# A spectral layer's forward column transform in four 64 by 64 tiles of TensorE, six steps a layer

**Profile.** How to read it: one execution, slowest core, us unless ns; L and a number is a source line. 1 busy time by engine, 2 the same in 40 slices (tenths; PEclk the granted TensorE clock), 3 DMA queues, 4 the chain that set the end, 5 groups by cost and what they waited for, 6 DMA issues and landing times.

```text
span 662.9 us, 28505 instructions; the slowest of 8 cores (651.2 to 662.9 us)
## 1 busy us (share of the span) xinstructions
PE 559.9 (84%) x13517; PEld 422.4 (64%) x13517; DVE 270.3 (41%) x431; ACT 265.7 (40%) x402; POOL 251.1 (38%) x141
## 2 busy tenths in 40 slices
PE   5378596989889798999887999888889999987994
PEld 2137594867679587768876777888577742233563
DVE  4279854303284520237362023637211100068547
ACT  0366320253572124448211434731134467742542
POOL 2286824345580624657060665626000000035001
PEclk8597799899999979999898999989899999978987
DMA  3500002310000131000014100000510000000000
GB/s 90 148 21 2 18 31 64 100 44 4 5 7 3 47 116 45 4 4 8 3 27 137 44 4 4 9 3 23 161 62 5 4 3 0 1 0 1 0 1 16
DMA packets 7353, 21.04 MB, mean 32 GB/s; under 512 B 1028, under 2 KB 2436, under 8 KB 7076
## 3 DMA queue, kind: packets, MB, share of 16 engines
q1 hardware_dynamic: 6788, 18.39, 9.1%
q10 hardware_dynamic: 384, 0.82, 0.5%
q0 software_dynamic: 64, 0.00, 0.1%
HBM read 12.40 MB, written 0.26 MB: 19 GB/s over the span
## 4 chain that ended last, share of the span: by engine, by line
PE 63%; DVE 11%; POOL 8%; issue 6%; DMA 6%; ACT 2%; SPq 2%; ACTq 0%; DVEq 0%; POOLq 0%
PE ps L910 20%; PE ps L940 9%; PE ps L873 8%; PE ps L919 7%; POOL modes L279 6%; PE ps L982 5%; PE ps L853 4%; DMA arena<-x 3%; DMA modes<-modes 3%; PE ps L968 2%; PE ps L896 2%; DVE arena L1078 2%; DVE modes L279 2%; ACT arena L1043 2%; PE ps L371 1%
## 5 line engine op out<-in xcount | busy, mean ns | idle before, releaser
L279 POOL TENSOR_TENSOR modes<-arena 128x1024 f32<-128x1024 f32 x56 | 133.1, 2412 | 81.2 <-ACT arena L1043 43.9
L910 PE MATMUL ps<-arena,modes 128*32 128x128 f32 x4096 | 130.2, 284 | 14.7 <-DMA modes<-modes 13.0
L910 PEld LDWEIGHTS ps<-arena,modes 128*32 128x32 f32 x4096 | 114.5, 114 | 35.0 <-DMA modes<-modes 16.5
L1154 DVE COPY arena<-ps 128x512 f32<-128x512 f32 x64 | 44.3, 692 | 180.3 <-PE ps L910 110.4
L853 PE MATMUL ps<-arena 128*64 128x80 f32 x2048 | 82.0, 245 | 26.9 <-DVE arena L1078 26.5
L853 PEld LDWEIGHTS ps<-arena 128*64 128x64 f32 x2048 | 79.1, 148 | 31.1 <-DVE arena L1078 21.6
L940 PEld LDWEIGHTS ps<-arena 64*64 64x64 f32 x4096 | 76.5, 135 | 33.6 <-issue 32.5
L1043 ACT ACTIVATE arena<-ps,arena 128x1024 f32<-128x1024 f32 x64 | 70.4, 1115 | 62.3 <-PE ps L940 62.3
L1078 DVE STREAM_TRANSPOSE arena<-modes 128x1024 f32<-128x1024 f32 x64 | 75.1, 1219 | 49.7 <-ACT arena L1043 38.2
L1038 ACT ACTIVATE arena<-ps 128x512 f32<-128x512 f32 x64 | 38.3, 598 | 135.4 <-PE ps L910 135.4
L940 PE MATMUL ps<-arena 64*64 64x64 f32 x4096 | 78.0, 219 | 9.9 <-issue 9.7
(11 more groups left out here) (139 smaller groups left out, 479.7 us busy)
## 6 DMA issues: line engine op xcount, KB each, us to landing
modes<-modes SPq DMA_DIRECT2D x56, 100.0 KB
arena<-sw SPq DMA_DIRECT2D x8, 640.0 KB, 4.7
arena<-x SPq DMA_DIRECT2D x5, 512.0 KB
arena<-tail_w SPq DMA_DIRECT2D x1, 1804.5 KB, 9.9
modes<-sw SPq DMA_DIRECT2D x4, 320.0 KB, 3.9
modes<-modes ACTq DMA_DIRECT2D x8, 100.0 KB
arena<-cwb SPq DMA_DIRECT2D x4, 64.5 KB, 1.9
arena<-x SPq DMA_DIRECT2D x1, 256.0 KB, 23.0
```

Of the source, the lines that this page charges most:

```text
L279: ops.tensor_tensor(halves[e % 6].rearrange("p (h w) -> p h w", w=32), src[:, 0], src[:, 1], ALU.subtract if odd else ALU.add).then_inc(do ...
L910: m = mm(bank(Z_RING[n % 2])[32 * part:32 * part + 32, 128 * c:128 * c + 128], V[qd][:, c0:c0 + 32], back_h[:, 128 * part:128 * part + 128 ...
L1154: nc.vector.tensor_copy(dst, src).then_inc(z_dve, 1)
```

**Old kernel.**

- time, median of 3 runs: 664.07 us (661.41 to 670.96)
- profiled execution: 664.72 us
- its slowest core's span: 662.9 us
- busy PE / PEld / DVE / ACT / POOL: 84 / 64 / 41 / 40 / 38%
- chain: PE, DVE, POOL, issue, DMA: 63, 11, 8, 6, 6%
- column transform, PE, line 873: 54.0 us busy, 1280 records, 7.6% of the chain
- its eviction, DVE, line 1130: 22.4 us, 48 of 480 ns
- spreads, POOL, line 294: 2040 ns (arena), 1892 ns (modes), each 128x1024

**Computes.**

```python
M1 = M2 = 20
def _spectral_conv(x, w):
    x_ft = jnp.fft.rfft2(x, norm='ortho')
    out = jnp.einsum('bixy,ioxy->boxy', x_ft[:, :, :M1, :M2], w.astype(x_ft.dtype))
    out_ft = jnp.zeros((B, w.shape[1], H, W // 2 + 1), dtype=x_ft.dtype)
    out_ft = out_ft.at[:, :, :M1, :M2].set(out)
    return jnp.fft.irfft2(out_ft, s=(H, W), norm='ortho')
...
for sw, cw, cb in ((sw0, cw0, cb0), (sw1, cw1, cb1), (sw2, cw2, cb2), (sw3, cw3, cb3)):
    x1 = _spectral_conv(x, sw)
    x2 = jnp.einsum('bchw,oc->bohw', x, cw) + cb[None, :, None, None]
    x = _gelu(x1 + x2)
```

**Patch.** The column transform is done in 64 by 64 tiles: partitions 0 to 63 and 64 to 127 of Y are each multiplied with their own 40 columns of the table, into two neighbouring banks, one for each kind of image. A step takes eight channel pairs in place of four, so there are six steps in a layer. The ring is two pairs of banks, and the eviction reads both banks of a pair, interleaving the two kinds on the way. The mixing's ring of banks moves, and the waits are counted in the new steps: the spreads into the memory of Y wait for step 5 of 6, where they waited for 9 or 10 of 12.

```diff
-    over_h = np.zeros((2, HW, 4 * KR))
-    h6 = over_h.reshape(2, HW, 2, 2, MODES, 2)
+    over_h = np.zeros((2, HW, 2, 2, MODES))
...
-        h6[i, :, 0, 0, :, i], h6[i, :, 0, 1, :, i] = cos, -sin
-        h6[i, :, 1, 0, :, i], h6[i, :, 1, 1, :, i] = sin, cos
+        over_h[i, :, 0, 0], over_h[i, :, 0, 1] = cos, -sin
+        over_h[i, :, 1, 0], over_h[i, :, 1, 1] = sin, cos
...
-        Y_RING, F2_RING, S_RING, Z_RING = (2, 3, 6, 7), (4, 5, 1, 7), (0, 2, 3, 6), (2, 3)
+        Y_RING, F2_RING, S_RING, Z_RING = (2, 3, 6, 7), (4, 0), (2, 3, 6, 7), (2, 3)
...
                 for n in (5, 6, 8, 9):
-                    pool.wait_ge(f2_ps, l * 12 + (9 if n < 7 else 10))
+                    pool.wait_ge(f2_ps, l * 6 + 5)
                     spread(n)
...
-                sp.wait_ge(f2_ps, l * 12 + 12)
+                sp.wait_ge(f2_ps, l * 6 + 6)
                 sp.dma_start(stage_last[0:64, :], t["sw"][l, 256:320]).then_inc(staged[2], 16)
...
-                for n in range(12):
-                    tt, k = divmod(n, 4)
+                for n in range(6):
+                    tt, k = divmod(n, 2)
                     M = 128 if tt < 2 else 64
                     if tt == 0:
 
-                        pe.wait_ge(y_sb, l * 32 + 24 + 2 * (k + 1))
-                    if n >= 4:
-
-                        pe.wait_ge(f2_sb, l * 12 + n - 3)
-                    for c in range(4):
+                        pe.wait_ge(y_sb, l * 32 + 24 + 4 * (k + 1))
+                    if n >= 2:
+
+                        pe.wait_ge(f2_sb, l * 6 + n - 1)
+                    for c in range(8):
                         for ri in range(2):
                             for p in range(0, M, 64):
-                                c0 = ((4 * k + c) * 2 + ri) * MODES * G + tt * 128 + p
-                                m = mm(bank(F2_RING[n % 4])[p:p + 64, 2 * KR * c:2 * KR * c + 2 * KR], Y[:, c0:c0 + 64],
-                                       over_h[:, 2 * KR * ri:2 * KR * ri + 2 * KR], start=ri == 0, stop=ri == 1)
+                                c0 = ((8 * k + c) * 2 + ri) * MODES * G + tt * 128 + p
+                                for i in range(2):
+                                    rows = slice(64 * i, 64 * i + 64)
+                                    m = mm(bank(F2_RING[n % 2] + i)[p:p + 64, KR * c:KR * c + KR], Y[rows, c0:c0 + 64],
+                                           over_h[rows, KR * ri:KR * ri + KR], start=ri == 0, stop=ri == 1)
                     m.then_inc(f2_ps, 1)
...
-                act.wait_ge(f2_ps, l * 12 + 10)
+                act.wait_ge(f2_ps, l * 6 + 5)
                 spread(7, by_act=True)
...
-                for n in range(12):
-                    tt, k = divmod(n, 4)
+                for n in range(6):
+                    tt, k = divmod(n, 2)
...
-                    src = bank(F2_RING[n % 4])[0:M, 0:8 * KR].rearrange("p (g k c) -> p k g c", g=4, c=2)
-                    nc.vector.tensor_copy(dst[:, :, 4 * k:4 * k + 4], src).then_inc(f2_sb, 1)
-                    if k == 3:
-                        dve.wait_ge(f2_sb, l * 12 + n + 1)
+                    b = F2_RING[n % 2]
+                    src = ps[0:M, b:b + 2, 0:8 * KR].rearrange("p c (g k) -> p k g c", g=8)
+                    nc.vector.tensor_copy(dst[:, :, 8 * k:8 * k + 8], src).then_inc(f2_sb, 1)
+                    if k == 1:
+                        dve.wait_ge(f2_sb, l * 6 + n + 1)
```

More of the change, by code:

```diff
@@ L67, in dft_tables @@
     crossed = lambda a: np.concatenate([a[:, HW:], a[:, :HW]], axis=1)
-    return {"t_over_w": over_w.reshape(128, J * KR), "t_over_h": over_h.reshape(128, 4 * KR),
+    return {"t_over_w": over_w.reshape(128, J * KR), "t_over_h": over_h.reshape(128, 2 * KR),
             "t_back_h": np.concatenate([real, imag, crossed(real), crossed(imag)], axis=1),
@@ L95, in take @@
             return arena[:, top[0] - n:top[0]]
-        over_w, over_h, back_h, back_w = take(J * KR), take(4 * KR), take(512), take(128)
+        over_w, over_h, back_h, back_w = take(J * KR), take(2 * KR), take(512), take(128)
         cwb = take(129)
@@ L1119, in _ @@
                             turn(l, u, quarter)
-                for n in range(12):
-                    tt, k = divmod(n, 4)
+                for n in range(6):
+                    tt, k = divmod(n, 2)
                     M = 128 if tt < 2 else 64
-                    if n == 8:
+                    if n == 4:
                         dve.wait_ge(xt_sb, l * 3 + 1)
-                    dve.wait_ge(f2_ps, l * 12 + n + 1)
+                    dve.wait_ge(f2_ps, l * 6 + n + 1)
                     c0 = tt % 2 * 1280
                     dst = F2[0:M, c0:c0 + 1280].rearrange("p (k g c) -> p k g c", g=CH // 2, c=2)
-                    src = bank(F2_RING[n % 4])[0:M, 0:8 * KR].rearrange("p (g k c) -> p k g c", g=4, c=2)
-                    nc.vector.tensor_copy(dst[:, :, 4 * k:4 * k + 4], src).then_inc(f2_sb, 1)
-                    if k == 3:
-                        dve.wait_ge(f2_sb, l * 12 + n + 1)
+                    b = F2_RING[n % 2]
[3 more added lines that the diff above has]
+                        dve.wait_ge(f2_sb, l * 6 + n + 1)
                         dst = Xt[0:M, tt * 1280:(tt + 1) * 1280].rearrange("p (x k r i) -> p r x k i",
```

**Outcome.** New time over old: 1.031, so slower.

The changed kernel takes 688.79 us (median of 4 runs, 681.54 to 689.43), beside 667.17 us for the kernel before in the same comparison. The ratio is 1.031, with a 95% interval of 1.019 to 1.044: slower by about 21 us. That it is slower is clear of the noise; whether by more than 2% is not, as the interval starts at 1.9%. The forecast was 661 us, within 654 to 667.

The account below looks back on a forecast made before the run. GpSimd's spreads were taken to bound the changed stretch; their gate would open after 9.5 us for 10.3, saving 0.8 us a layer, 3 us for four. Forecast 661 us, 8 times in 10 within 654 to 667.

Parts of the forecast that it names:

- What bounds the stretch: Column transform to spectrum transfers: GpSimd's spreads set the end, so only time to their gate counts, 10.3 of 22.7 us.
- The pace of the new products: Column transform: 128 records take 1.86 us, against 2.2 us for two old steps; gate after 9.5 us for 10.3.
- The rival named for the other side: Column transform: output transform's issue idling, 2.4 ns a record, costs 6 us over 2560 records, giving 667 us; no separate chance.
- The coarser gates move nothing: Waits counted in coarser steps, like fewer, longer VectorE evictions, change nothing on the path GpSimd sets; no cost counted.
- VectorE's slack: VectorE has about 2 us of slack in the changed stretch and waits for GpSimd, so its evictions don't set the end.

**Why the prediction was wrong.**

The main cause is the supply of instructions to TensorE. The new products need twice the instructions, these come in blocks of 256 at 3.45 us or more from one to the next, and TensorE stood idle for 17.3 us on the slowest core in front of the column transform's records, where it was 0.3 us before.

- **What bounds the stretch: right.** It said that GpSimd's spreads, which start at a step near the end of the column transform, set the end of the mixing. In the changed kernel the start of the spreads moved from 10.3 to 16.2 us after the start of the transform (means over eight cores and four layers), and the end of the mixing moved with it, from 22.5 to 28.3 us.
- **The pace of the new products: wrong, and this is the step that failed.** It took the price of a step from the output transform, in the same four tiles: 14.5 ns a record, 1.86 us a step of 128 records for 2.2 us before, so that the spreads could start 9.5 us after the start of the transform. A burst of 128 records did take 2.07 us, 16.2 ns each. But it was followed by 0.9 to 1.7 us of idle time in most cases, since TensorE had no instructions: they come in blocks of 256, that is 128 matmul records and their 128 weight loads, one every 3.45 us at best. All 114 idle spells of over 0.25 us in the column transforms of the eight cores end 1.2 to 1.6 us after a packet of instructions, 16 KB, has ended. On a core at full clock the spreads started after 15.4 us: 4.9 us of that was idle time, and about 1 us the slower pace within the bursts. The 640 records of a layer are five blocks, about 17.2 us, and a core that kept full clock took 17.1 us, for 13.4 us of the old 320 records. With the old products in the new steps no such idle time was left and the kernel took 674.42 us, 1.2% above the kernel before, where the changed kernel was 3.1% above it. With 64 moving columns in place of 40 it took 683.9 us, and with products that nobody reads added ahead of the steps 683.75 us, both 3.0% above the kernel before: how many columns TensorE moves in those products no longer matters, only how many instructions it takes. In the run with added work a step had 130 records and the gaps still stood 128 apart.
- **Why the output transform misled.** Its 64 records in 0.93 us stand between long products (512 moving columns, 8 records). The two together are 72 records in 1.79 us, so that a block lasts about 3.2 us and little idle time is left behind it. The 9.7 us of "issue" idle before it in the profile of the kernel before were the same shortage, already showing: on the eight cores all 138 such spells of over 0.1 us end 1.2 to 1.6 us after a packet of instructions.
- **The rival named for the other side: the right mechanism, mis-sized.** Issue starvation was to cost 2.4 ns a record, 6 us in all, for 667 us. It measured 17.3 us idle over 2560 records on the slowest core, 6.8 ns each. The rival took a price per record from a stage whose blocks last 3.2 us; where they last 2.07 us, more of the 3.45 us is left to wait.
- **"The coarser gates move nothing": wrong as a sentence, though the sum counted five whole steps.** Coarse steps with the old products let the spreads start 1.1 us later in each layer, since the end of step 5 of 6 is the end of step 10 of 12 and two spreads had needed 9.
- **The clock, not foreseen.** On the slowest core TensorE's granted clock fell from 1.00 to 0.50 (of the levels 2.4 and 1.2 GHz) for the last 8 us of the transform in the third layer, and records took 40 ns. It fell below 1.00 in 19 of the 32 column transforms. The 13 at full clock had the start of the spreads at 15.7 us and the mean of all is 16.2, so this is about 0.5 of the 5.9 us. It may be less: with 64 moving columns the clock stayed at 1.00 in 30 of 32, and the spreads started at the same 16.2 us. "TensorE: Matmul & The Clock Gate" of the Trainium skill, section "HAM oscillation — how this bites in real kernels", tells of clocks lost to waits between bursts; here waits of 0.65 us behind each step of the old products left it at 1.00, and so, in 30 of 32 column transforms, did the gaps of the products with 64 moving columns. What brings it down with 40 stays open.
- **VectorE's slack: right.** It went from 48 to 24 evictions, 22.4 to 19.7 us, and the end of the mixing followed the gate of the spreads all the same.

The sum, per layer, at the start of the spreads: 1.1 us of the 5.9 come with the coarse steps alone, 4.8 us with the new products, of which about 0.5 or less may be the clock's. Four layers give 23 us, and the medians differ by 21.6 us. The two do not match as closely as they look: the spans of the profiled executions differ by 15.7 us in the mean over the cores, since the stretches behind the mixing, from the backward transforms on, were 7.5 us shorter in all, and why is not known.

**What to carry to other kernels.**

Price a stream of small products by its instructions too: 128 records (products with a load each) in less than about 3.5 us outran the supply here, and smaller tiles that halve the columns but double the instructions then lose. Before copying a per-record price from another stage, look at what stands between its records, and at how much "issue" idle time it has. When steps are made coarser, count the gates of other engines again in the old steps.

**What the runs showed that was not expected.**

- The supply of instructions to TensorE: one block of 16 KB (256 instructions) at 3.45 to 4.0 us spacing in long runs of short products, with 0.9 to 1.7 us idle in most of them. A packet begins 1.0 us or more after TensorE has started on a block, takes 0.9 to 1.5 us, and TensorE goes on 1.2 to 1.6 us after it has ended. The old products used a block up in 4.4 us (128 records of 34.5 ns) and hardly idled; the backward transform, 448 records in 13.40 us in the kernel before, needs one in 3.8 us and is close to the limit.
- In bursts a 64 by 64 record takes 16.2 ns with 40 moving columns and 16.3 ns with 64: between these two the columns are no part of its price.
- Fillers of full array size between the bursts, 0.70 to 1.13 us each, cost the kernel nothing: the spreads started after 16.35 us for 16.2, and the time was 3.0% above the kernel before, for 3.1% without them.
